# Last odd expert outputs added by TensorE, three pairs of banks, and a new order in a language-model tower kernel

### Which function is being tuned?

```python
def fake_quant(w):
    scale = jnp.max(jnp.abs(w)) / 127.0
    wq = jnp.round(w / scale) * scale
    return w + jax.lax.stop_gradient(wq - w)
# tok: x (32, 512) int32, emb (125, 128), conv (128, 1, 2)
e = fake_quant(emb)[x]                       # padded by one token at the left
h = relu(depthwise_conv(e, fake_quant(conv)))
# attention, (128, 128) weight
u = layernorm(h)
scores = tanh((u @ W) @ u.T)
h = h + softmax(scores) @ u
# experts: 8 of 128 x 128, top 2 of 8 by the gate
x = layernorm(h)
probs = softmax(x @ gate_w + mean(ins @ rmod_w))
combine = probs kept for the top two experts, 0 for the others    # (tokens, 8)
eo  = einsum('nl,eld->end', x, expert_w) + expert_b
mod = gam[:, None, None] * eo + bet[:, None, :]    # gam, bet from ins, gamma_w, beta_w
h = h + einsum('ne,end->nd', combine, mod)
```

### What was edited?

The experts of the last two sequences take three pairs of banks in turn (`ps_o`, `ps_y`, `ps_s`). For tiles 2 and 3 of the last sequence, TensorE adds the four odd outputs and the started `acc` by five products with the identity into `ps_a` or `ps_b`, ScalarE copies that sum to `acc`, VectorE adds the four even outputs onto it, the last of them straight into `out_sb`, and the odd sums and finishing additions of these two tiles are gone. The last half of the output is stored as two transfers, the one of tile 2 issued by ScalarE. The conv step is spread over the partitions by a transpose early on, not by an fp32 product ahead of the taps. The fillers ahead of the embedding products, behind the first twelve, go from 2 + 2 + 3 to one group of 4. All four engines' lists get another order.

```diff
+        THREE_FROM = 2 * J
+        SUMMED_BY_PE = 2
         def y_slot(b, j):
...
-            if i % 2:
-                return ps_s, (i - 2 if i - 2 > first else None)
-            return ps_y, (i - 2 if i - 2 >= first else first - 1)
+            if i < THREE_FROM:
+                if i % 2:
+                    return ps_s, (i - 2 if i - 2 > first else None)
+                return ps_y, (i - 2 if i - 2 >= first else first - 1)
+            return (ps_o, ps_y, ps_s)[(i - THREE_FROM) % 3], (i - 3 if i > THREE_FROM else None)
...
-                nc.tensor.matmul(ps_taps[0][:, STEP_AT:STEP_AT + 1], one32[:, :], conv_quant[:, :],
-                                     start=True, stop=True)
...
+            def spread_conv_step():
+                pe.wait_ge(conv_step, 2)
+                nc.tensor.transpose(ps_o[0][:, STEP_AT:STEP_AT + 1], conv_quant[:, :].to_broadcast([1, P]),
+                                    ident[0:1, 0:1]).then_inc(step_mm, 1)
...
+            def sum_odd(j):
+                i = (B - 1) * J + j
+                pe.wait_ge(acc_init, B)
+                pe.wait_ge(y_odd_done, i + 1)
+                at = (ps_a, ps_b)[j % 2][:, j * D:(j + 1) * D]
+                for n in range(HE):
+                    nc.tensor.matmul(at, ident[:, :], y_odd[i // 2 % 4][:, i % 2, n, :], start=(n == 0), stop=False)
+                nc.tensor.matmul(at, ident[:, :], acc[B - 1][:, j, :], start=False, stop=True).then_inc(summed_mm, 1)
...
             spread_rows(1)
-            keep_warm(ps_b, 2)
+            spread_conv_step()
             spread_emb_max()
             spread_taps(0)
             spread_taps(1)
-            keep_warm(ps_b, 2)
             spread_rows(2)
-            keep_warm(ps_b, 3)
+            keep_warm(ps_b, 4)
             embed(0)
...
+            experts(3, 3, 1)
+            experts(2, 3, 0)
             experts(3, 0, 0)
-            experts(3, 3, 1)
+            sum_odd(2)
             experts(3, 1, 0)
             experts(3, 2, 0)
+            sum_odd(3)
             experts(3, 3, 0)
...
+            def take_sum(j):
+                act.wait_ge(summed_mm, j - (J - SUMMED_BY_PE) + 1)
+                nc.scalar.activation(acc[B - 1][:, j, :], (ps_a, ps_b)[j % 2][:, j * D:(j + 1) * D], ACT.Copy)\
+                  .then_inc(sum_taken, 1)
...
             y_out(3, 3)
+            take_sum(2)
+            take_sum(3)
+            store_tile_2()
...
             def add_expert(b, j, e):
+                from_pe = b == B - 1 and j >= J - SUMMED_BY_PE
+                before = acc[b][:, j, :]
                 if e == 0:
-                    dve.wait_ge(acc_init, b + 1)
+                    if from_pe:
+                        dve.wait_ge(sum_taken, j - (J - SUMMED_BY_PE) + 1)
+                    else:
+                        dve.wait_ge(acc_init, b + 1)
...
+                last = from_pe and e == HE - 1
+                ins = nc.vector.scalar_tensor_tensor((out_sb if last else acc)[b][:, j, :],
...
             add_expert(3, 3, 3)
-            finish(3, 2, 1)
-            finish(3, 3, 1)
...
+            add_odd(3, 0, 2)
             finish_on_pool(1, 2, 2)
-            add_odd(2, 2, 2)
             finish_on_pool(2, 0, 2)
-            add_odd(3, 0, 2)
             finish_on_pool(2, 2, 2)
-            add_odd(3, 2, 1)
-            add_odd(3, 3, 1)
             finish_on_pool(3, 0, 2)
```

More of the change, by code:

```diff
@@ L320, in tower_kernel @@
         odd_added = sem("odd_added")
+        summed_mm = sem("summed_mm")
+        sum_taken = sem("sum_taken")
         finished = [[sem(f"finished{b}_{pair}") for pair in range(J // 2)] for b in range(B)]
@@ L362, in _ @@
                 sp.dma_start(out_rows[b, :, :, :], out_sb[b][:, :, :]).then_inc(out_stored, 16)
[L363 to L368, removed]
+            sp.wait_ge(finished[B - 1][0], 2)
+            sp.dma_start(out_rows[B - 1, :, 0:J // 2, :], out_sb[B - 1][:, 0:J // 2, :]).then_inc(out_stored, 16)
+            sp.wait_ge(finished[B - 1][1], 2)
+            sp.dma_start(out_rows[B - 1, :, J - 1, :], out_sb[B - 1][:, J - 1, :]).then_inc(out_stored, 16)
+            sp.wait_ge(out_stored, 16 * (B + 2))
         @block.tensor
@@ L482, in embed @@
                     pe.wait_ge(table_ready, 1)
+                if b == 1:
+                    pe.wait_ge(h_scaled, 1)
                 for part in range(2):
@@ L596, in experts @@
                 banks, before = y_slot(b, j)
-                if before is None:
+                if banks is ps_o and before is None:
+                    pe.wait_ge(h2_done, 2 * B)
+                elif before is None:
                     pe.wait_ge(tanh_done, B * J)
@@ L633, in _ @@
             spread_attn_max()
+            embed(3)
             instruction_means()
-            embed(3)
+            mean_products()
             turn_u1(0)
-            mean_products()
+            bias_products()
+            project(0)
             centre_experts(0)
-            project(0)
-            bias_products()
+            spread_weight_max()
             scores(0, 0)
+            spread_bias_max()
             turn_u1(1)
             scores(0, 1)
-            spread_bias_max()
+            centre_gate()
             scores(0, 2)
-            spread_weight_max()
+            project(1)
             scores(0, 3)
-            project(1)
             centre_experts(1)
-            centre_gate()
             scores(1, 0)
@@ L653, in _ @@
             attend(0, 0)
+            attend(0, 1)
             scores(1, 2)
+            attend(0, 2)
+            turn_u1(2)
             scores(1, 3)
-            turn_u1(2)
-            attend(0, 1)
-            attend(0, 2)
             attend(0, 3)
             turn_h2(0, 0)
+            project(2)
+            turn_h2(0, 1)
             attend(1, 0)
-            turn_h2(0, 1)
-            project(2)
             attend(1, 1)
+            gate(0)
             attend(1, 2)
-            gate(0)
             scores(2, 0)
-            turn_u1(3)
             scores(2, 1)
             attend(1, 3)
+            turn_u1(3)
+            experts(0, 0, 1)
+            experts(0, 0, 0)
             scores(2, 2)
-            experts(0, 0, 0)
             project(3)
@@ L682, in _ @@
             attend(2, 0)
+            attend(2, 1)
+            gate(1)
+            experts(0, 1, 0)
+            experts(0, 2, 1)
             scores(3, 2)
-            experts(0, 1, 0)
-            gate(1)
             scores(3, 3)
-            experts(0, 1, 1)
-            attend(2, 1)
             experts(0, 2, 0)
@@ L691, in _ @@
             attend(2, 3)
+            experts(0, 3, 1)
+            experts(0, 3, 0)
             attend(3, 0)
+            turn_combine(1)
             attend(3, 1)
-            turn_combine(1)
-            experts(0, 3, 0)
             bias_rows(1)
-            experts(0, 2, 1)
             attend(3, 2)
+            attend(3, 3)
             turn_h2(2, 0)
             turn_h2(2, 1)
-            experts(0, 3, 1)
-            attend(3, 3)
             turn_h2(3, 0)
+            experts(1, 0, 1)
+            turn_h2(3, 1)
+            experts(1, 0, 0)
+            experts(1, 1, 1)
             gate(2)
-            experts(1, 0, 0)
-            turn_h2(3, 1)
             experts(1, 1, 0)
-            experts(1, 0, 1)
-            experts(1, 1, 1)
             gate(3)
@@ L712, in _ @@
             experts(1, 3, 1)
+            experts(2, 0, 1)
+            experts(2, 1, 1)
             experts(1, 2, 0)
-            experts(2, 0, 1)
+            experts(2, 2, 1)
             experts(1, 3, 0)
-            experts(2, 1, 1)
+            experts(2, 0, 0)
             turn_combine(2)
-            experts(2, 2, 1)
-            bias_rows(2)
-            experts(2, 0, 0)
             experts(2, 3, 1)
             experts(2, 1, 0)
+            bias_rows(2)
             experts(3, 0, 1)
@@ L860, in _ @@
             attn_out()
+            norm_1(1)
+            p_hi(0)
             relu(3)
-            p_hi(0)
-            norm_1(1)
             tanh(0, 0)
@@ L885, in _ @@
             gate_exp(0)
+            norm_1(3)
             tanh(2, 0)
@@ L888, in _ @@
             tanh(2, 1)
-            exp(2, 0)
+            y_out(0, 0)
             tanh(2, 2)
@@ L893, in _ @@
             tanh(2, 3)
+            exp(2, 0)
             exp(2, 1)
+            h2_hi(1)
+            y_out(0, 1)
             tanh(3, 0)
-            h2_hi(1)
             tanh(3, 1)
-            y_out(0, 0)
+            gate_exp(1)
+            y_out(0, 2)
             tanh(3, 2)
             tanh(3, 3)
-            gate_exp(1)
-            y_out(0, 1)
             exp(3, 0)
             exp(3, 1)
+            y_out(0, 3)
             combine_out(1)
-            y_out(0, 2)
             h2_hi(2)
-            y_out(0, 3)
             h2_hi(3)
-            gate_exp(2)
             y_out(1, 0)
@@ L914, in _ @@
             gate_exp(3)
+            gate_exp(2)
             y_out(1, 3)
             y_out(2, 0)
+            y_out(2, 1)
             combine_out(2)
```

(178 more changed lines are left out.)

57 lines of the change are left out of this document (23 added, 34 removed).

### What did one profiled run look like?

How to read it: one execution, slowest core, us unless ns; L and a number is a source line. 1 busy time by engine, 2 the same in 40 slices (tenths; PEclk the granted TensorE clock), 3 DMA queues, 4 the chain that set the end, 5 groups by cost and what they waited for, 6 DMA issues and landing times.

```text
span 85.4 us, 1795 instructions; the slowest of 8 cores (83.4 to 85.4 us)
## 1 busy us (share of the span) xinstructions
PE 75.0 (88%) x513; PEld 48.6 (57%) x513; DVE 68.8 (81%) x322; ACT 57.6 (67%) x138; POOL 45.4 (53%) x107
## 2 busy tenths in 40 slices
PE   4999997999999999999999979999989999977000
PEld 3768996496547798884375669688333333311000
DVE  4778196979992079889899599999999999999950
ACT  0692333749999999999899495185698896790000
POOL 5204815065006920757101418439888899999960
PEclk9999999999999999999999999999999999999975
DMA  0288100000000000000000000000003000030303
GB/s 26 44 227 241 29 8 4 0 0 0 0 0 0 12 0 0 0 4 0 0 0 0 8 4 0 0 0 0 0 0 130 0 4 0 0 123 0 123 0 123
DMA packets 3493, 2.37 MB, mean 28 GB/s; under 512 B 494, under 2 KB 3100, under 8 KB 3484
## 3 DMA queue, kind: packets, MB, share of 16 engines
q1 hardware_dynamic: 3162, 2.18, 8.3%
q10 hardware_dynamic: 322, 0.08, 0.5%
HBM read 1.21 MB, written 1.05 MB: 26 GB/s over the span
## 4 chain that ended last, share of the span: by engine, by line
PE 46%; POOL 18%; DVE 13%; ACT 10%; issue 8%; POOLq 0%; DVEq 0%; ACTq 0%
PE ps_o L544 14%; POOL half_sums L1747 9%; PE ps_s L526 5%; PE ps_b L375 5%; PE ps_y L613 5%; ACT y_odd L848 4%; POOL out_sb L1763 3%; ACT th L810 3%; PE ps_a L505 3%; DVE acc L1314 2%; PE ps_a L513 2%; PE ps_o L469 2%; PE ps_y L392 2%; PE ps_a L490 2%; DVE stats L1192 2%
## 5 line engine op out<-in xcount | busy, mean ns | idle before, releaser
L544 PEld LDWEIGHTS ps_o<-u,probs 128*128 128x128 f32 x128 | 15.7, 192 | 1.1 <-issue 0.2
L544 PE MATMUL ps_o<-u,probs 128*128 128x129 f32 x128 | 16.1, 276 | 0.0
L1314 DVE SCALAR_TENSOR_TENSOR acc<-ps_y,combine_y,acc 128x128 f32<-128x128 f32 x40 | 13.8, 344 | 0.4
L848 ACT ACTIVATE y_odd<-ps_y,combine_y 128x128 f32<-128x128 f32 x40 | 11.4, 377 | 2.3 <-PE ps_y L613 1.2
L810 ACT ACTIVATE th<-ps_s,unscale 128x512 f32<-128x512 f32 x16 | 10.7, 682 | 0.3 <-PE ps_s L526 0.3
L1747 POOL TENSOR_TENSOR half_sums<-y_odd 128x512 f32<-128x512 f32 (+1 forms) x9 | 10.3, 1148 | 0.0
L613 PE MATMUL ps_y<-expert_hi,h2T_hi 128*128 128x512 f16 x20 | 7.6, 382 | 1.7 <-DVE acc L1314 1.5
L1314 DVE SCALAR_TENSOR_TENSOR acc<-ps_s,combine_y,acc 128x128 f32<-128x128 f32 x24 | 8.3, 346 | 0.2
L819 ACT ACTIVATE probs<-th 128x1024 f32<-128x1024 f32 x8 | 8.3, 1058 | 0.1
L613 PE MATMUL ps_y<-expert_hi,h2T_lo 128*128 128x512 f16 x20 | 7.6, 379 | 0.0
L613 PE MATMUL ps_y<-expert_lo,h2T_hi 128*128 128x512 f16 x20 | 7.6, 379 | 0.0
(11 more groups left out here) (257 smaller groups left out, 186.6 us busy)
## 6 DMA issues: line engine op xcount, KB each, us to landing
out_dram<-out_sb SPq DMA_DIRECT2D x3, 256.0 KB, 2.0
expert_w<-in_L_ffn_expert_w_dram SPq DMA_DIRECT2D x1, 512.0 KB, 4.4
beta_w<-in_L_ffn_beta_w_dram SPq DMA_DIRECT2D x1, 512.0 KB, 6.6
out_dram<-out_sb SPq DMA_DIRECT2D x2, 128.0 KB, 1.8
attn_w<-n_attention_weights_dram ACTq DMA_DIRECT2D x1, 64.0 KB, 2.9
emb<-in_L_tok_emb_weight_dram SPq DMA_DIRECT2D x1, 56.0 KB
y<-in_x_dram ACTq DMA_DIRECT2D x1, 8.0 KB, 2.1
emb<-in_L_tok_emb_weight_dram SPq DMA_DIRECT2D x1, 6.5 KB
```

The lines of the kernel that those rows point to most:

```text
L544: last = nc.tensor.matmul(o, probs[b % 2][:, t, s * P:(s + 1) * P], u1[b][:, t, 0:D + 1], start=(t == 0), stop=(t == J - 1))
L848: last = nc.scalar.activation(y_odd[i // 2 % 4][:, i % 2, n, :], y, ACT.Copy, scale=combine_y[b][:, j, HE + n:HE + n + 1])
L1314: nc.vector.scalar_tensor_tensor(acc[b][:, j, :], y_slot(b, j)[0][0][:, e * D:(e + 1) * D], combine_y[b][:, j, e:e + 1], acc[b][:, j, :], ...
```

### What were the times without the change?

| what | us |
|---|---|
| time, median of 3 runs (87.01 to 87.07) | 87.05 |
| the profiled execution's own time | 87.13 |
| its span, first to last instruction, slowest core | 85.4 |
| VectorE busy, share of the span | 68.8 (81%) |
| TensorE matmuls busy | 75.0 (88%) |
| ScalarE busy | 57.6 (67%) |
| GpSimd busy | 45.4 (53%) |

### What was expected?

The prediction took VectorE and GpSimd together to bound the last stretch. From 87.05 us it took 2.1 at the end and 0.5 at the start, new orders zero, giving 84.45 us, predicted as 84.5, range 83.4 to 86.0.

### Faster or slower?

| | before | after |
|---|---|---|
| time, median of the runs, us | 87.06 (87.01 to 87.19, 4 runs) | 82.71 (82.66 to 83.27, 4 runs) |
| the profiled execution's own time | 87.13 | 82.68 |
| its span, slowest core | 85.4 | 80.7 |
| end of VectorE's last operation, slowest core | 82.82 | 78.69 |
| VectorE busy | 68.8 | 66.3 |

A forecast was written before the change was run, and what follows sets the result against it.

The forecast's parts named there:

- the new orders: On all engines: changed list orders counted as zero, since they can hide waits of VectorE or make new ones.
- the head: Kernel start: the first embedding product can start near 7.0, 0.8 us earlier, of which 0.5 us is counted.
- VectorE is full: Last stretch, 75 to 80 us: VectorE busy 4.75 of 5.00 us, with no room for new work.
- the tail: Kernel end: without VectorE's two finishing additions, the end moves from 82.82 to about 80.75, 2.1 us less.
- the other side: Last two tiles: odd outputs some 2 us later idle VectorE, order loses another 1 us: 87.5 us; slower given 0.08.

### Why the forecast of 84.5 us missed: the new orders were counted as nothing

The direction was right and the size was not: 4.35 us measured, 2.6 forecast.

**The main cause, as measured.** Two gains that hold each other up. TensorE adds the odd outputs of the last two tiles, so that nothing follows VectorE's last even sum; with that part alone undone the kernel took 85.20 us, a ratio to the kernel before of 0.9763 instead of 0.9512, 2.2 us more. And the new orders, which need the third pair of banks: with all the other parts in place and the orders old it took 85.06 us, ratio 0.9778, 2.3 us more. The head brings some 0.6 us in the trace. These add up to more than 4.35, because the first is worth less without the second.

**"The new orders on all engines I count as zero."** This is the step that failed. They are worth 2.3 us. The traces of the kernel with the orders old and all else new, and of the changed kernel, slowest core each, show where. From the first tanh to the low part of the last sequence's normed tokens took 40.67 us with the old orders and 39.56 with the new, 1.1 us less, with TensorE idle for 0.16 us of it instead of 0.88: about half of the gain lies in the middle of the kernel, where TensorE, not VectorE, is the full engine. From there to the end of the last even sum took 20.38 and 19.41 us, 1.0 less. The other 0.3 us is there at the first tanh (20.04 and 19.72); as that varies from 19.72 to 20.03 among the four kernels with the new orders, it is not shown to be the orders'.

In the last of these stretches two things show. The first: VectorE makes the weights of the last sequence ahead of the sums of the one before, and the last odd outputs end at 73.50 us instead of 76.44. TensorE's sums of them, and its last even product behind these, are then done before VectorE asks for them, where with the old orders VectorE waited 0.64 us for that product. The second: VectorE's even sums alternate between tiles. A sum behind one of another tile starts 0.26 us later, behind one of its own tile 0.385 us; the old order had 12 of the latter kind, the new has 7, and the 63 steps from sum to sum take 17.50 us instead of 18.40. That the place in the list costs time was tested alone: with the sums of the last two sequences put tile by tile, 24 of the latter kind, the kernel took 85.13 us, 2.2 us more than the changed one by the ratios. The clue was in the trace of before, rows of three sums of one tile, 0.385 us apart, beside alternating ones 0.26 apart:

```profile
75.42 1.11 DVE L1314 SCALAR_TENSOR_TENSOR acc<-ps_y,combine_y,acc 128x128 f32<-128x128 f32 x3
76.48 0.35 DVE L1314 SCALAR_TENSOR_TENSOR acc<-ps_s,combine_y,acc 128x128 f32<-128x128 f32 x1
76.75 0.34 DVE L1314 SCALAR_TENSOR_TENSOR acc<-ps_y,combine_y,acc 128x128 f32<-128x128 f32 x1
```

I read "VectorE is full" as a fixed amount of work, and it was not fixed. How the 1.0 us divides between earlier weights and alternating sums was not settled, and no run changed TensorE's order alone, so the 1.1 us of the middle is read from traces. The order of the last 32 even sums alone, with the old orders around it, gave 85.37 us, no gain, as its shorter sums were paid for by waits for products and weights.

The Trainium skill ("VectorE: DVE Perf Modes", section "The DRAIN you can't avoid") tells that the next operation starts when the pipeline has emptied, or earlier if it is not held, and that in a row of copies a semaphore after each cost nothing extra. The trace agrees with the earlier start, 0.258 us apart for operations of 0.344 us. On the semaphore the sums here show another result than the copies, and it decides for them: each sum updates a semaphore, and one that waits on the sum right before it starts 0.127 us later than an independent one.

**"The end moves from 82.82 to about 80.75: 2.1 us" (the tail).** VectorE was to end with its last even sum, without the two finishing additions. Right in size for the kernel as changed: 2.17 us of VectorE's time come back when it is undone. The reason given for it, that both finishing additions waited for GpSimd, was half right:

```profile
80.83 0.72 DVE L1325 TENSOR_TENSOR out_sb<-acc,odd_sum 128x128 f32<-128x128 f32 x1
```

The first began 0.08 us after the last sum; only the second waited, 0.55 us, and the two additions themselves took the other 1.44. TensorE's ten products took 2.3 us of its list (1.16 and 1.12), where 2.5 were estimated. But the sum took the 2.1 us from rows of before alone, as if it held whatever the orders were. With tail and head alone on the old orders the kernel took 85.19 us, ratio 0.9756: both together gave 2.1 us. There the ten products were no work for idle gaps, they stood ahead of the last even product.

What was left out is the store. From VectorE's last operation to the end of the span it took 2.58 us before and 2.00 after; the last store had stood behind another in its queue (issued 0.27 us after the data, now 0.03) and carried 128 KB, landing in 1.8 us, where 64 KB land in 1.6. Splitting it was not enough for that: with the store split and VectorE's two finishing additions back, the last store was again issued 0.26 us after the data, and the same stretch took 2.59 us.

**"That product can start near 7.0: 0.8 us, of which I count 0.5" (the head).** The first embedding product was to start 0.8 us earlier. It started at 7.19, 0.61 us earlier, not 0.8, since the four fillers left ahead of it ran until then, while its table was made at 6.80. The first tanh came 0.70 us earlier, and in the traces of the six other kernels with this head 0.33 to 0.57. The term was about right.

**"If the odd outputs come some 2 us later, VectorE idles" (the other side).** The odd outputs of the last two tiles might have come late, as TensorE's sums now need them. They came 3.3 us earlier. The danger was real: on the old orders, where they came only as much earlier as the head gave (0.35 us), VectorE waited 0.64 us.

**The third pair of banks** was given no term of its own. Alone it is worth nothing that can be measured (85.06 us with it, 85.19 without, orders old), and with the new orders it cannot be left out: with two pairs the kernel took 93.32 us. TensorE's waits for banks in the trace of before were therefore no measure of what a third pair gives.

### What carries over to other kernels?

Where a full engine does chains of short dependent operations, count how many stand right behind the one that they wait for: alternating two chains gave 0.13 us each here, but only with buffers for both and a producer in the same order. Before taking work off the tail, look when its inputs are ready, and what else upstream (here, weights made late by the same full engine) sets that. Do not price a new order by the last stretch alone: about half of what it gave here came tens of us earlier, where another engine was the full one. A part that gives nothing alone, such as another pair of banks, can be what lets the others work, so judge it by leaving it out of the whole as well as by adding it alone.

### What did the runs show of the hardware?

The cores of one execution do not step TensorE's clock up at the same time. In the kernel before, core 0 and core 4 ran the same list; eight products of 128 columns took 0.45 us from group to group on the one at 7 us, and 0.85 on the other (begun at 7.80, the next eight at 8.65), until some 9.9 us (first core 0, then core 4, TensorE alone):

```profile
6.96 0.61 PE L490 MATMUL ps_a<-table_hi,onehot 125*128 125x128 f16 x8 [0.17 <-DVE table_hi L986]
7.41 0.61 PE L490 MATMUL ps_a<-table_lo,onehot 125*128 125x128 f16 x8
```

```profile
8.65 1.06 PE L490 MATMUL ps_a<-table_lo,onehot 125*128 125x128 f16 x8
...
9.93 0.87 PE L490 MATMUL ps_o<-table_hi,onehot 125*128 125x128 f16 x8
10.64 0.61 PE L490 MATMUL ps_o<-table_lo,onehot 125*128 125x128 f16 x8
```

That is 56 against 106 ns a product, the levels of 2.4 and 1.2 GHz, while the granted clock of the stretch reads 1.00 on both; TensorE had been busy since 1.13 us on both, with no gap ahead of the step. The early cores began their first tanh at 18.6 us and ended at 83.5, the late ones at 20.4 and 85.4, and the late ones set the time. After the change the two groups are still there (78.9 to 79.4 and 80.6 to 80.7 us). So the head's gain is one of the late cores: the first layer statistics of the early ones stand at 9.0 us before and at 8.8 to 9.0 after. The Trainium skill ("TensorE: Matmul & The Clock Gate", Part 1) tells that the moment of the step does not follow the kernel's start and differs from run to run for the same kernel; the trace agrees and shows it between the cores of one run.
